# An attention step in which the q and the k projection of the pair after next stand together, ahead of the value product

## The chip, the cores and the metric

One of the cores of a Trainium2 chip runs the whole layer as one program. The engines are TensorE (PE; PEld is its weight load), VectorE (DVE), ScalarE (ACT), GpSimd (POOL) and SyncE (SP, which issues DMAs). The metric is device time in microseconds (us), lower is better.

## The reference

The reference builds 256 image tokens and 128 text tokens of width 192 for each of 8 batches, and applies one attention block and one mixture of experts. Only the attention is touched here:

```python
def _L0_attn_ref(x, w_qkv, w_o):                       # x: layernorm(h), 8 x 384 x 192
    qkv = jnp.einsum('bpv,havn->bhapn', x, w_qkv)      # 12 heads of 64
    q, k, v = (qkv[:, :, 0], qkv[:, :, 1], qkv[:, :, 2])
    scores = jnp.einsum('bhqn,bhkn->bhqk', q, k) / scale
    attn = jax.nn.softmax(scores, axis=-1)
    out = jnp.einsum('bhqk,bhkn->bhqn', attn, v)
    out = out.transpose(0, 2, 1, 3).reshape(b, p, h * n)
    return jnp.einsum('bpi,ij->bpj', out, w_o)
```

## The kernel before, in words

Each engine has its own instruction stream, written out in order; semaphores tie the streams together. Attention runs over 8 batches, and each batch over 6 pairs of heads, p = 0 to 5: 48 steps. The first batch and the last are written out, the six between are a hardware loop. The work is pipelined over three steps. In step p, TensorE does, in this order:

1. `scores` of pair p + 1, parts 0 and 1 (a part is 128 of the 384 query rows; both heads; 6 matmuls a part), into `sbank`;
2. `project(..., 0)`: q of pair p + 2, 5 matmuls of 384 columns, into one bank;
3. `head_pair`: the value product of pair p - 1 (12 matmuls) into one bank, once all the transposed probabilities of the step before are copied out;
4. `scores` of pair p + 1, part 2, which reuses the scores' bank of part 0 once its exponentials are done;
5. `project(..., 1)`: k of pair p + 2, 5 matmuls, into one bank;
6. `transpose_probs`: six groups of three 128 x 128 transposes of pair p, one bank each. They are called T0 to T5 here: T0 is head 0 and T1 head 1 of column block 0, T2 and T3 of block 1, T4 and T5 of block 2.

Some steps have a tail behind the transposes: step 0 the output rows and the values of the batch, step 2 a transpose for the router (`route_transpose`), step 3 the transpose of the next batch's tokens and the router's logits, step 5 the router's ranks.

The banks of points 2, 3, 5 and 6 come from a ring of four (`BankRing`): the n-th fill waits until the fill four before it has been copied out. A step has nine fills: q, value product, k, T0 to T5. So T3 waits for the bank of k, T4 for T0's and T5 for T1's.

The other engines follow in their own order. ACT (line 911 exponentials, 891 and 893 the high parts of q and k, 897 copies of transposes): exponentials of part 0; q; exponentials of part 1; k; T0; exponentials of part 2; T2 to T5. DVE: row maximum of parts 0 and 1 (L1240); inverse sums of part 0 (L1244); low part of q (L1149, which frees q's bank); copy of the value product into `oT` (L1249); inverse of part 1; row maximum of part 2; scaling of part 1 (L1254, two instructions); low part of k (L1152, which frees k's bank); copy of T1 into `pT` (L1259, which frees T1's bank); then what the router wants; inverse and scaling of part 2. The low part of q or k is the projection less its high part, so it comes behind ACT's copy. POOL scales part 0 (L472).

The last batch has no projections in its steps 4 and 5, so 46 steps have them.

Of the kernel before, what the change touches and what calls it, by code (L numbers as in the profile page):

```python
# [27 lines left out]
NPAIR = HEADS // 2  # L28
# [107 lines left out]
def fused_layer_kernel(nc, xp0, xp1, xp2, txt, W0, b0, W1T, b1, W2T, b2, WfT, bf, idx0, idx1, idx2,  # L136
# [10 lines left out]
    with ctx:  # L147
# [385 lines left out]
        def _(pe):  # L533
# [69 lines left out]
            ring = BankRing(pe, g_full, g_free)  # L603
# [112 lines left out]
            qk_made = step_made = ring.mark()  # L716

            def batch(b, route, more, first):
                nonlocal qk_made, step_made

                for p in range(NPAIR):
                    scored = more or p + 1 < NPAIR
                    projected = more or p + 2 < NPAIR
                    if scored:
                        ring.copied(b, qk_made)
                        scores(b, p + 1, 0)
                        scores(b, p + 1, 1)
                    if projected and p == NPAIR - 2:
                        ring.copied(b, step_made)
                    if projected:  # L730
                        project(b, (p + 2) % NPAIR, 0)
                    ring.copied(b, step_made)
                    if first and p == 0:
                        ring.skip()
                    else:
                        head_pair(b, p - 1 if p else NPAIR - 1)
                    pair_made = ring.mark()
                    if scored:
                        scores(b, p + 1, 2)
                    if projected:  # L740
                        project(b, (p + 2) % NPAIR, 1)
                    qk_made = ring.mark()
                    for j in range(MT):
                        for hd in range(2):
                            transpose_probs(b, p, hd, j)
                    if p == 0:
                        if not first:
                            ring.copied(b, pair_made)
                            for m in range(MT):
                                output_rows(b, m)  # L750
                            for m in range(MT):
                                for j in range(2):
                                    values(b, m, j)
                    elif p == 2 and route:
                        for kt in range(2):
                            route_transpose(b, b - 1, kt)
                    elif p == 3:
                        if more:
                            transpose_tokens(b, b + 1)
                        if route:  # L760
                            ring.copied(b, step_made)
                            route_logits(b)
                    elif p == 5:
                        if route:
                            route_rank(b, b - 1)
                        ring.skip(3)
                    step_made = ring.mark()
# [74 lines left out]
        def _(act):  # L842
# [100 lines left out]
            def batch(b, route, more, first):  # L943

                for p in range(NPAIR):
                    scored = more or p + 1 < NPAIR
                    made = more or p + 2 < NPAIR
                    if scored:
                        exp(b, p + 1, 0)
                    if made:  # L950
                        projected(b, p, 0)
                    if scored:
                        exp(b, p + 1, 1)
                    if first and p == 0:
                        seen.skip()
                    else:
                        seen.passed()
                    if made:
                        projected(b, p, 1)
                    probs_copied(b, 0, 0)  # L960
                    if scored:
                        exp(b, p + 1, 2)
                    seen.passed()
                    for j in range(1, MT):
                        for hd in range(2):
                            probs_copied(b, hd, j)
                    if first and p == NPAIR - 2:
                        expert_high(b)
                    if p == 0:
                        if not first:  # L970
                            expert_high(b)
                            for m in range(MT):
                                seen.passed()
                            for m in range(MT):
                                for j in range(2):
                                    values(b, m, j)
                    elif p == 2 and route:
                        copy_rows(b - 1)
                        for kt in range(2):
                            route_transposed(b, kt)  # L980
                    elif p == 3:
                        if more:
                            tokens(b)
                        if route:
                            logits_copied(b)
                    elif p == 5:
                        if route:
                            gap_exp(b - 1)
                            seen.passed()
                        seen.skip(3)  # L990
# [63 lines left out]
        def _(dve):  # L1054
# [256 lines left out]
            def batch(b, route, more, first):  # L1311
                r = b - 1

                for p in range(NPAIR):
                    scored = more or p + 1 < NPAIR
                    made = more or p + 2 < NPAIR
                    if not more and p == NPAIR - 2:
                        dve.engine_nop().then_inc(w_done, 1)
                    if scored:
                        row_max(b, p + 1, 0)  # L1320
                        row_max(b, p + 1, 1)
                    if route and p == 1:
                        route_norm(b, r)
                    if scored:
                        inverted(b, p + 1, 0)
                    if made:
                        projected(b, p, 0)
                    if first and p == 0:
                        seen.skip()
                    else:  # L1330
                        pair_copied(b, p - 1 if p else NPAIR - 1)
                    if scored:
                        inverted(b, p + 1, 1)
                        row_max(b, p + 1, 2)
                        scaled(b, p + 1, 1)
                    if made:
                        projected(b, p, 1)
                    seen.passed()
                    probs_copied(b)
                    if route and p == 2:  # L1340
                        route_rows(r)
                    elif route and p == 4:
                        route_choose(b, r)
                    elif route and p == 5:
                        route_masks(r)
                    if scored:
                        inverted(b, p + 1, 2)
                        scaled(b, p + 1, 2)
                    seen.skip_passed(2 * MT - 2)
                    if first and p == NPAIR - 2:  # L1350
                        for part in range(3):
                            expert_low(b, part)
                    if p == 0:
                        if not first:
                            for m in range(MT):
                                output_added(b, r, m)
                                expert_low(b, m)
                            for m in range(MT):
                                for j in range(2):
                                    values(b, m, j)  # L1360
                    elif p == 2:
                        if route:
                            seen.passed()
                            seen.passed()
                        if more:
                            normalised(b + 1)
                    elif p == 3:
                        if more:
                            tokens(b)
                        if route:  # L1370
                            seen.passed()
                            seen.logits_mark = seen.mark()
                    elif p == 5:
                        if route:
                            route_weights(r)
                            route_slots(b, r)
                        seen.skip(3)
# [178 lines left out]
```

## Time and profile before

| | us |
|---|---|
| median of 3 runs | 924.39 (923.22 to 925.03) |
| the profiled execution, device time | 924.17 |
| its span, first to last instruction | 922.3 |
| attention steps, in the span | about 87 to 631 |

| engine | busy us | share of the span |
|---|---|---|
| PE | 795.1 | 86% |
| DVE | 612.2 | 66% |
| ACT | 511.6 | 55% |
| POOL | 356.3 | 39% |

In the timeline a row is a start, a length, an engine, a line of the kernel, an operation, output<-input, the number of instructions merged into it, and, in brackets, how long the engine was idle just before and what ended that. Starts count from the span's start. Rows of one engine may overlap by a tenth or two of a microsecond, since an instruction starts while the end of the last is still under way.

### The profile page before, as it was taken

To read this page: it belongs to the slowest core of one execution; us is meant where nothing else is said; L and a number is where in the kernel's file an instruction comes from. 1 tells how busy PE (TensorE), PEld (TensorE's weight loads), DVE (VectorE), ACT (ScalarE), POOL (GpSimd) and SP (SyncE) were. 2 spreads that over 40 slices of the span, in tenths; PEclk is the share of its full clock that TensorE was granted. 3 is DMA by queue.
4 is the path that set the end of the run, shared out by engine and by line. 5 is a ranking of instruction groups with operands and counts; after the bars stand their busy time and mean duration, and the time that the engine had idled before them with its cause. 6 is when DMAs were issued, how large, how long until landed. Compare 5 with 4: busy or idle time off the path is not lost.

```text
span 922.3 us, 19152 instructions
## 1 busy us (share of the span) xinstructions
PE 795.1 (86%) x5452; PEld 654.6 (71%) x5453; DVE 612.2 (66%) x1618; ACT 511.6 (55%) x1355; POOL 356.3 (39%) x399
## 2 busy tenths in 40 slices
PE   2648989999999999999999999985089999999994
PEld 1347657767667767667767667654079999999993
DVE  0346876787787787787787787762336666666663
ACT  1315676666666666666665665660056666555551
POOL 6741222325325325325325324323315555444444
PEclk9988999999999999999999999997579999999998
DMA  6504004400400400400400400267748888888882
GB/s 153 118 7 119 1 7 157 163 2 35 162 0 34 162 0 34 162 0 34 162 0 34 162 0 35 103 250 298 225 153 215 216 225 215 218 219 221 225 221 44
DMA packets 46990, 110.51 MB, mean 120 GB/s; under 512 B 6577, under 2 KB 34066, under 8 KB 39442
## 3 DMA queue, kind: packets, MB, share of 16 engines
q0 software_dynamic: 17248, 51.38, 21.3%
q1 hardware_dynamic: 29138, 57.73, 19.1%
q10 hardware_dynamic: 576, 1.06, 0.4%
q8 instruction: 14, 0.23, 0.1%
q14 instruction: 14, 0.11, 0.0%
HBM read 74.27 MB, written 36.05 MB: 120 GB/s over the span
## 4 chain that ended last, share of the span: by engine, by line
PE 60%; DVE 14%; ACT 9%; issue 9%; POOL 5%; DMA 2%; DVEq 1%; POOLq 0%; ACTq 0%; SPq 0%
PE bank L810 12%; PE bank L660 7%; PE sbank L823 7%; PE sbank L640 7%; PE bank L628 6%; PE bank L668 5%; ACT pr L911 5%; PE bank L619 4%; PE bank L651 4%; POOL g L422 3%; DVE pr L1254 3%; PE sbank L824 3%; DVE nmax L1240 3%; ACT pT L897 2%; PE bank L798 2%
## 5 line engine op out<-in xcount | busy, mean ns | idle before, releaser
L472 POOL TENSOR_SCALAR pr<-pr,rinv 128x384 f32<-128x384 f32 x96 | 125.3, 1315 | 312.7 <-DVE rinv L1244 299.8
L911 ACT ACTIVATE pr<-sbank,nmax 128x384 f32<-128x384 f32 x288 | 165.3, 586 | 78.1 <-DVE nmax L1240 77.8
L1240 DVE TENSOR_REDUCE nmax<-sbank 128x2 f32<-128x768 f32 x144 | 133.3, 953 | 17.3 <-PE sbank L640 12.6
L504 POOL DMA_INDIRECT out<-yv,dst x62 | 98.5, 1589 | 114.1 <-DVE yv L1458 97.1
L651 PE MATMUL bank<-ident,pr 128*128 128x128 f32 x864 | 112.7, 276 | 18.8 <-DVE kT L1152 18.0
L1028 ACT ACTIVATE hg<-bank,bi_t 128x256 f32<-128x256 f32 x186 | 78.0, 475 | 87.8 <-PE bank L810 87.7
L651 PEld LDWEIGHTS bank<-ident,pr 128*128 128x128 f32 x864 | 96.5, 141 | 32.4 <-DVE kT L1152 28.9
L810 PE MATMUL bank<-xT,wu 128*128 128x256 f32 x930 | 115.7, 282 | 0.7 <-DVE xT L1432 0.4
L628 PE MATMUL bank<-xb,wq 128*128 128x384 f32 x480 | 112.3, 366 | 2.1 <-DVE xb L1136 1.5
L810 PEld LDWEIGHTS bank<-xT,wu 128*128 128x128 f32 x930 | 109.9, 191 | 5.9 <-issue 4.0
L1442 DVE TENSOR_TENSOR hT<-hg,hT 128x512 fp32r<-128x512 f32 x93 | 61.6, 690 | 78.5 <-ACT hT L1033 78.5
L823 PE MATMUL sbank<-wd,hT 128*128 x372 | 110.3, 365 | 0.8 <-DVE yv L1455 0.8
L640 PE MATMUL sbank<-kT,qT 64*128 64x384 f32 x864 | 102.3, 359 | 7.0 <-ACT pr L911 5.5
L897 ACT ACTIVATE pT<-bank 128x384 f32<-128x384 f32 x240 | 103.3, 509 | 3.6 <-PE bank L651 3.4
L660 PE MATMUL bank<-pT,v 128*64 128x384 f32 x576 | 103.5, 494 | 1.7 <-ACT pT L897 0.9
L640 PEld LDWEIGHTS sbank<-kT,qT 64*128 64x128 f32 x864 | 71.2, 185 | 42.7 <-ACT pr L911 31.4
L628 PEld LDWEIGHTS bank<-xb,wq 128*128 128x128 f32 x480 | 82.5, 195 | 26.0 <-issue 23.2
L824 PE MATMUL sbank<-wd,hT 128*128 x372 | 93.1, 250 | 0.0
L461 POOL DMA_INDIRECT routed_rows<-rows,sloti x48 | 47.2, 983 | 73.6 <-issue 60.1
L1254 DVE TENSOR_SCALAR pr<-pr,rinv 128x384 f32<-128x384 f32 x192 | 74.4, 430 | 1.7
L660 PEld LDWEIGHTS bank<-pT,v 128*64 128x64 f32 x576 | 37.5, 136 | 47.6 <-issue 45.3
L824 PEld LDWEIGHTS sbank<-wd,hT 128*128 128x128 f32 x372 | 71.1, 191 | 0.0
(166 smaller groups left out, 1144.0 us busy)
## 6 DMA issues: line engine op xcount, KB each, us to landing
wu<-up_parts POOLq DMA_DIRECT2D x32, 1152.0 KB, 6.9
up_parts<-up SPq DMA_DIRECT2D x8, 1152.0 KB, 4.1
down_parts<-down SPq DMA_DIRECT2D x8, 1152.0 KB, 6.5
wd<-down_parts SPq DMA_DIRECT2D x1, 9216.0 KB, 27.3
xr<-routed_rows SPq DMA_DIRECT2D x32, 258.0 KB, 3.0
down<-in_WoT SPq DMA_DIRECT2D x8, 576.0 KB, 5.6
up<-in_WiT SPq DMA_DIRECT2D x8, 384.0 KB, 3.5
raw_last<-in_WiT SPq DMA_DIRECT2D x16, 192.0 KB, 4.3
```

The lines of the kernel that those rows point to most:

```text
L472: pool.tensor_scalar(pr[p % 2][:, hd, 0, :], pr[p % 2][:, hd, 0, :], rinv[:, p % 2, 0, hd:hd + 1], None, ALU.mult).then_inc(p_norm, 1)
L628: last = pe.matmul(bank[g][:, 0:SEQ], wq[:, w_, c0:c0 + P], xb[x_][:, kt, :], start=i == 0, stop=i == len(STACKED) - 1)
L640: last = pe.matmul(sbank[:, half + hd, 0:SEQ], qT[p % 2][a][r_, m * P:(m + 1) * P], kT[p % 2][c][r_, :], start=i == 0, stop=i == len(PARTS ...
L651: last = pe.transpose(bank[g][:, m * P:(m + 1) * P], pr[p % 2][:, hd, m, j * P:(j + 1) * P], ident[:])
L660: last = pe.matmul(bank[g][hd * DH:(hd + 1) * DH, 0:SEQ], v[:, j, n * DH:(n + 1) * DH], pT[:, hd, j, :], start=j == 0, stop=j == MT - 1)
L810: last = pe.matmul(HB[q][:, c * BR:(c + 1) * BR], wu[u][:, w_, f * P:(f + 1) * P], xT[u][x_][:, kt, :], start=k == 0, stop=k == len(STACKE ...
L823: pe.matmul(YB[j][:, 0:2 * D], hT[u][0][:, f, j * P:(j + 1) * P], parts, start=f == 0, stop=False)
L824: last = pe.matmul(YB[j][:, 0:D], hT[u][1][:, f, j * P:(j + 1) * P], high, start=False, stop=f == FT - 1)
L897: act.activation(pT[:, hd, j, :], bank[g][:, 0:SEQ], ACT.Copy).then_inc(g_free[g], 1)
L911: act.activation(pr[p % 2][:, hd, m, :], sbank[:, half + hd, 0:SEQ], ACT.Exp, bias=nmax[:, p % 2, m, hd:hd + 1], accum_out=rsum[:, p % 2, ...
L1240: dve.tensor_reduce(nmax[:, p % 2, m, :], sbank[:, half:half + 2, 0:SEQ], AX_X, ALU.max, negate=True).then_inc(s_max, 1)
L1254: dve.tensor_scalar(pr[p % 2][:, hd, m, :], pr[p % 2][:, hd, m, :], rinv[:, p % 2, m, hd:hd + 1], None, ALU.mult).then_inc(v_norm, 1)
```

## The change

The k projection moves from behind part 2 of the scores to right behind the q projection. The mark `qk_made`, by which the next step's scores wait for the projections' copies, moves with it. On ACT only the ring's count changes places: k's copy and the bank of the value product swap, and the order of ACT's instructions stays. On DVE the low part of k moves from behind the scaling of part 1 to right behind the low part of q, ahead of the copy of the value product. The ring's order becomes q, k, value product, T0 to T5: T3 now waits for the value product's bank. No instruction is added or removed.

```diff
 (TensorE)
                     if projected:
-                        project(b, (p + 2) % NPAIR, 0)
+                        for j in range(2):
+                            project(b, (p + 2) % NPAIR, j)
+                        qk_made = ring.mark()
                     ring.copied(b, step_made)
...
                         head_pair(b, p - 1 if p else NPAIR - 1)
                     pair_made = ring.mark()
                     if scored:
                         scores(b, p + 1, 2)
-                    if projected:
-                        project(b, (p + 2) % NPAIR, 1)
-                    qk_made = ring.mark()
                     for j in range(MT):
...
 (ScalarE)
                     if scored:
                         exp(b, p + 1, 1)
+                    if made:
+                        projected(b, p, 1)
                     if first and p == 0:
                         seen.skip()
                     else:
                         seen.passed()
-                    if made:
-                        projected(b, p, 1)
                     probs_copied(b, 0, 0)
...
 (VectorE)
                     if made:
                         projected(b, p, 0)
+                        projected(b, p, 1)
                     if first and p == 0:
                         seen.skip()
                     else:
                         pair_copied(b, p - 1 if p else NPAIR - 1)
                     if scored:
                         inverted(b, p + 1, 1)
                         row_max(b, p + 1, 2)
                         scaled(b, p + 1, 1)
-                    if made:
-                        projected(b, p, 1)
                     seen.passed()
                     probs_copied(b)
```

## Rows read from the trace of the kernel before

**Rows 1.** The page, busy time, share and instructions of each engine.
```profile
PE 795.1 (86%) x5452; PEld 654.6 (71%) x5453; DVE 612.2 (66%) x1618; ACT 511.6 (55%) x1355; POOL 356.3 (39%) x399
```

**Rows 2.** The page's costliest groups: busy us, mean ns | idle before, its releaser.
```profile
L651 PE MATMUL bank<-ident,pr 128*128 128x128 f32 x864 | 112.7, 276 | 18.8 <-DVE kT L1152 18.0
```

**Rows 3.** Timeline of PE, an ordinary step (step 4) and the next one's start.
```profile
334.81 1.15 PE L628 MATMUL bank<-xb,wq 128*128 128x384 f32 x5
335.89 2.16 PE L660 MATMUL bank<-pT,v 128*64 128x384 f32 x12
...
341.01 1.20 PE L651 MATMUL bank<-ident,pr 128*128 128x128 f32 x9 [0.19 <-DVE kT L1152]
342.14 1.16 PE L640 MATMUL sbank<-kT,qT 64*128 64x384 f32 x10
```

**Rows 4.** Timeline of DVE in the same step.
```profile
338.09 0.56 DVE L1249 COPY oT<-bank 128x384 f32<-128x384 f32 x1 [0.50 <-PE bank L660]
...
338.81 0.96 DVE L1240 TENSOR_REDUCE nmax<-sbank 128x2 f32<-128x768 f32 x1
...
340.40 0.56 DVE L1152 TENSOR_TENSOR kT<-bank,kT 128x384 fp32r<-128x384 f32 x1
340.87 0.55 DVE L1259 COPY pT<-bank 128x384 f32<-128x384 f32 x1
```

**Rows 5.** Timeline of PE: products of the projections' size, back to back (values).
```profile
79.47 2.88 PE L619 MATMUL bank<-wq,xb 128*128 128x384 f32 x15
```

**Rows 6.** Timeline of PE, last batch, step 4, which has no projections.
```profile
612.38 1.86 PE L651 MATMUL bank<-ident,pr 128*128 128x128 f32 x15
614.98 0.55 PE L651 MATMUL bank<-ident,pr 128*128 128x128 f32 x3 [0.74 <-DVE pT L1259]
```

**Rows 7.** Timeline of DVE, step 3 of a loop batch, then step 5's row maximum.
```profile
327.06 0.56 DVE L1149 SCALAR_TENSOR_TENSOR qT<-bank,qT 128x384 fp32r<-128x384 f32 x1 [0.21 <-ACT qT L891]
327.53 0.55 DVE L1249 COPY oT<-bank 128x384 f32<-128x384 f32 x1
328.18 0.17 DVE L1244 RECIPROCAL rinv<-rsum 128x2 f32<-128x2 f32 x1
328.28 0.96 DVE L1240 TENSOR_REDUCE nmax<-sbank 128x2 f32<-128x768 f32 x1
...
347.41 0.96 DVE L1240 TENSOR_REDUCE nmax<-sbank 128x2 f32<-128x768 f32 x1
```

**Rows 8.** Timeline of ACT, step 3, then the end of step 5's part 1.
```profile
326.53 0.49 ACT L891 ACTIVATE qT<-bank 128x384 fp32r<-128x384 f32 x1
...
327.93 0.22 ACT L911 ACTIVATION_READ_ACCUMULATOR pr<-sbank,nmax 128x1 f32 x1
...
329.52 0.58 ACT L911 ACTIVATE pr<-sbank,nmax 128x384 f32<-128x384 f32 x1
...
330.63 1.73 ACT L897 ACTIVATE pT<-bank 128x384 f32<-128x384 f32 x4
...
346.74 0.22 ACT L911 ACTIVATION_READ_ACCUMULATOR pr<-sbank,nmax 128x1 f32 x1
```

**Rows 9.** Timeline of PE, step 3: T3 to T5 and the tail's transposes.
```profile
330.53 1.20 PE L651 MATMUL bank<-ident,pr 128*128 128x128 f32 x9 [0.82 <-DVE kT L1152]
331.57 0.82 PE L611 MATMUL bank<-ident,xnb 128*128 128x128 f32 x6
```

**Rows 10.** Timeline of PE: the tails of step 2 and of step 5.
```profile
321.67 0.86 PE L676 MATMUL bank<-ident,rows 128*96 128x128 f32 x6 [0.88 <-DVE rows L1184]
...
351.31 0.40 PE L691 MATMUL bank<-msum,tri 128*128 128x24 f32 x2 [0.49 <-DVE pre L1211]
```

**Rows 11.** Timeline of PE, first batch, step 5, behind its longest idle time.
```profile
139.32 1.31 PE L640 MATMUL sbank<-kT,qT 64*128 64x384 f32 x6 [3.05 <-ACT pr L911]
```

**Rows 12.** Stretches: us, PE, PEld, DVE, ACT, POOL busy, granted clock, DMA share, GB/s.
```profile
139.30:142.30 3.00, 2.98 (x11) 2.48 (x12) 2.68 (x7) 1.47 (x5) 2.46 (x2) 0.51 1.04 436
322.46:333.56 11.10, 10.28 (x79) 7.93 (x78) 9.32 (x25) 8.10 (x24) 2.47 (x2) 1.00 0.00 0
```

## The prediction

> **What bounds the kernel now.** I read the page first: PE is the busiest engine over the span [rows 1]. Then the costliest groups: within attention PE stands still mainly in front of the transposes, until DVE has made the low part of k, 18.0 us in all [rows 2]. That is the wait at T3, which fills the bank that k left, and it is all that the edit can remove. Then one step at a time in the timelines. In an ordinary step (1 and 4) PE runs without a gap to T2, waits 0.19 us, and finishes T3 to T5 [rows 3]. On DVE, what ends that wait is a chain: row maximum of part 2 (338.81), scaling of part 1, low part of k (340.40), then T3 on PE at 341.01 [rows 3, 4]. The row maximum begins as soon as PE has part 2 of the scores. So in this place the step is bound by a loop through both engines: PE up to the scores of part 2, DVE's three pieces, and PE's last three transposes.
>
> **The change, part by part.** No instruction is added or taken away, and no DMA or queue of SP or POOL is touched; what counts is who waits for whom.
>
> *The wait that goes.* T3 now needs the bank of the value product, which DVE copies before it looks at part 2 at all. So T3 doesn't wait; nor does T4, whose bank ACT frees before its last exponentials.
>
> *The wait that comes.* T5 needs T1's bank, and DVE's copy of T1 still stands behind the row maximum and the scaling. Before, this was hidden: the copy began 0.47 us behind the low part of k [rows 4], and T5 came two groups behind T3. The trace shows the new wait in one place already. Step 4 of the last batch has no projections, so its scores of part 2 lead straight into the transposes, as they all will now. There 15 transposes run, and the last three wait 0.74 us for DVE's copy into `pT` [rows 6]. Behind that wait PE holds everything that follows in its queue: T5, the tail, the next step's scores.
>
> *An ordinary step.* k now stands ahead of the value product, so the value product, part 2 of the scores and DVE's chain begin later by five matmuls. Back to back 15 such products take 2.88 us, so five take 0.96 us [rows 5]; from q's start to the value product's it is 1.08 us [rows 3], which has a change of line in it. I take 0.96, as q and k follow each other in one kind, and keep 1.08 as the bound. On DVE the copy of T1 takes the slot of the low part of k, at nearly the same length (0.55 for 0.56 us [rows 4]). So T5 starts where T3 started, plus 0.96. Behind T5's start there is one group where there were three: two groups less. A group is 0.33 to 0.37 us (15 transposes in 1.86 us, with or without the last one's tail [rows 6]); two are 0.68, bounds 0.66 to 0.74. The step grows by 0.96 - 0.68 = **0.28 us**, bounds 0.96 - 0.74 = 0.22 and 1.08 - 0.66 = 0.42. The low part of k itself costs nothing here: DVE is idle for 0.50 us ahead of `oT` [rows 4], this grows by 0.96, and 0.56 fits. It only just does, as ACT's high part of k has to wait for the exponentials of part 1. If that cover is gone, up to 0.56 us is added.
>
> *Step 3, where the cover is gone.* DVE comes late to this step, since it normalises the next batch's tokens at the end of step 2. Here the inverse of part 1 (328.18) follows ACT's exponentials of part 1, which end with the row at 327.93, by 0.25 us [rows 7, 8], and the row maximum follows at 328.28. After the change two more pieces stand between: ACT's high part of k at about 328.02, DVE's low part 0.53 later (as for q: 326.53 to 327.06 [rows 7, 8]), then the `oT` copy 0.47 later and the inverse 0.47 later again (327.06 to 327.53 [rows 7]): 329.49, which is 1.31 later. The row maximum of part 2, the scaling and T1's copy shift by 1.31, T5 starts at 330.53 + 1.31 = 331.84 [rows 9], and the tail could start 1.04 - 0.68 = 0.36 later, 0.63 us later than now. But ACT is then late too: its exponentials of part 2 start when the row maximum ends, at 328.28 + 1.31 + 0.97 = 330.56 in place of 329.52, so its four copies (0.41 to 0.43 apart) begin 1.04 later than 330.63 [rows 8]. The tail needs the banks of T2, T3 and T4. By T2's, at 331.67 + 0.49 + 0.05 = 332.21, it begins 0.64 late; by the copies behind it, its third fill waits a little more. I take **0.78 us** for the step; with no more than an ordinary step's price it would be 0.28.
>
> *Step 0* enters with DVE behind in the same way, for the router's slots; its output rows wait only for T2's bank at first: **0.70 us** by the same chain (0.64 to 0.78).
>
> *Step 2.* Its tail waits for DVE's `rows`, which follow T1's copy [rows 10]. That copy now begins 0.96 - 0.47 = **0.49 us** later.
>
> *Steps 4 and 5.* Step 4's router work on DVE also follows T1's copy, so DVE enters step 5 0.49 late where PE is 0.28 late. There the inverse of part 1 could stand at 346.74 + 0.25 = 346.99 [rows 8]; now it stands at 346.99 + 0.49 + 1.31 = 348.79, the row maximum at 348.89 in place of 347.41 [rows 7], 1.48 later, and the copy of T1 1.48 - 0.47 = 1.01 later. The ranks of the tail wait for DVE's masks behind that copy [rows 10]. Both steps together: **1.01 us**. Step 1 is ordinary: 0.28.
>
> *The sum.* A loop batch: 0.70 + 0.28 + 0.49 + 0.78 + 1.01 = 3.26 us; six of them 19.6. The first batch and the four steps of the last that have projections, by the same prices, are five ordinary steps at 0.28 less 0.12 for the one that has no value product (1.3), one step with `rows` (0.49), and three late ones at 0.5 to 0.7 (1.85); the first batch's step 5 stands 3.05 us for ScalarE anyway [rows 11] and counts as nothing. Together 3.6. Total 23.2 us. The time that goes (18.0) is inside this: each step's price is the new wait less the old. Later stages only shift, as the router and the experts start from the end of attention. Against the profiled execution: 924.17 + 23.2 = **947.4 us**; that execution is 0.22 below the median of the runs, so nothing is to be corrected. 0.2% of the kernel, about what a measurement can tell from no change, is 1.8 us.
>
> **The rivals.**
> - *The late steps cost no more than ordinary ones*, because DVE does the low part of k in time there too. Then 46 x 0.28 = 12.9 us: **937 us**. For it: ACT's high part of k is short. Against it: both pieces stand in program order in front of the `oT` copy, and in step 3 nothing on DVE is idle around it [rows 7].
> - *The wait goes and none comes (faster).* If T1's copy were done by the time that T4 has run, all of 18.0 us [rows 2] is gained: **906 us**. It decides at the point where the row maximum of part 2, the scaling and the copy take less than T0 to T4, five groups or 1.7 us from the end of the scores. Against it: in the ordinary step the row maximum alone is 0.96 us long and T3 starts 2.20 us behind its start [rows 3, 4], and rows 6 show PE waiting.
> - *The clock falls as well.* PE's idle time in steps 0 and 3 grows from 0.82 [rows 9] to some 1.6 us. After 3.05 us of standing still the granted clock was 0.51, the lower of the two levels (1.2 GHz), for 3.0 us [rows 11, 12], about 1.5 us lost. Thirteen such steps: 20 us more, **967 us**. Against it: the stretch with 0.82 us of idle time was granted 1.00, that is 2.4 GHz [rows 12]. The Trainium skill, "TensorE: Matmul & The Clock Gate", section "A second HAM failure mode: psum-queue depth-cycling", describes a kernel that cycled through PSUM banks, and in which short idles of the PE between groups of matmuls were enough to make its clock swing between both levels. By that rule this would be the outcome; the trace so far does not bear it out, since the kernel before already idles once in each step in just this way, at 1.00.
> - *Nothing measurable*, the new wait being as long as the old one everywhere: **924 us**. That needs five matmuls to be as short as two groups of transposes, and their bounds (0.96 and 0.74) are apart.
>
> **How the numbers follow.** The forecast, slower by some 23 us: 0.72. Late steps at the ordinary price: 0.13. Clock as well: 0.05. Nothing measurable: 0.04. Faster: 0.06. Slower than 0.2%: 0.72 + 0.13 + 0.05 = 0.90. The range takes in the forecast with its bounds (46 steps at up to 0.14 more would be 6 us, and late steps can wait for further copies) and the 937 case with its own (46 x 0.06 below it, 3 us): 933 to 957. Outside are the clock, the gain and no change, 0.15 in all.
>
> **What would show it.** In the changed kernel's groups, the idle time of L651 ended by DVE `kT` should be gone, and in its place one ended by DVE `pT` L1259, some 35 to 45 us in all, with 15 transposes before it and three behind. An ordinary step should last about 8.86 us in place of 8.58 (333.56 to 342.14), step 3 about 11.9, and the low part of k should stand in front of `oT` on DVE. The forecast is wrong if T5 doesn't wait, or if the wait appears but the row maximum of part 2 is not later than now, counted from the step's start; it is wrong in size if step 3's row maximum comes less than 1.3 us later.

## The result, and the profile after

The changed kernel takes 944.09 us (median of 4 runs, 940.66 to 945.67) against 924.29 us before (4 runs): a ratio of 1.021, 95% interval 1.018 to 1.024. It is 19.8 us slower; 947.4 was forecast. The profiled execution took 945.67 us, 21.5 more than that of before.

From the page of the changed kernel, engines and the costliest group of transposes, to be held against [rows 1, 2]:

```profile
PE 800.5 (85%) x5452; PEld 656.1 (70%) x5453; DVE 607.7 (64%) x1618; ACT 515.2 (55%) x1355; POOL 350.5 (37%) x399
...
L651 PE MATMUL bank<-ident,pr 128*128 128x128 f32 x864 | 119.2, 282 | 33.5 <-DVE pT L1258 31.3
```

The instructions are the same. Of the 18.0 us that PE waited for the low part of k, 2.2 are left, all in the first batch, and 31.3 us of waiting for DVE's copy of T1 (now line 1258) stand in their place. The timeline of PE shows where, in step 3 and then in step 4 (start, length, group, idle before):

```profile
330.89 1.33 PE L640 MATMUL sbank<-kT,qT 64*128 64x384 f32 x12
332.15 2.01 PE L628 MATMUL bank<-xb,wq 128*128 128x384 f32 x10
334.10 2.16 PE L660 MATMUL bank<-pT,v 128*64 128x384 f32 x12
336.18 0.80 PE L640 MATMUL sbank<-kT,qT 64*128 64x384 f32 x6
336.91 2.04 PE L651 MATMUL bank<-ident,pr 128*128 128x128 f32 x15
340.12 0.55 PE L651 MATMUL bank<-ident,pr 128*128 128x128 f32 x3 [1.17 <-DVE pT L1258]
340.73 0.85 PE L611 MATMUL bank<-ident,xnb 128*128 128x128 f32 x6
...
342.84 1.32 PE L640 MATMUL sbank<-kT,qT 64*128 64x384 f32 x12
344.09 2.01 PE L628 MATMUL bank<-xb,wq 128*128 128x384 f32 x10
346.03 2.16 PE L660 MATMUL bank<-pT,v 128*64 128x384 f32 x12
...
351.09 0.55 PE L651 MATMUL bank<-ident,pr 128*128 128x128 f32 x3 [0.38 <-DVE pT L1258]
351.56 0.61 PE L640 MATMUL sbank<-kT,qT 64*128 64x384 f32 x4
```

Ten projection matmuls now run together, 15 transposes follow part 2 of the scores, and T5 waits: 0.38 us in the ordinary step, 1.17 in step 3. T3 waited 0.19 and 0.82 before [rows 3, 9]. DVE in the same two steps, in the order that the change gives it:

```profile
336.99 0.56 DVE L1151 TENSOR_TENSOR kT<-bank,kT 128x384 fp32r<-128x384 f32 x1 [0.95 <-ACT kT L892]
337.46 0.55 DVE L1248 COPY oT<-bank 128x384 f32<-128x384 f32 x1
337.93 0.16 DVE L1243 RECIPROCAL rinv<-rsum 128x2 f32<-128x2 f32 x1
338.00 0.94 DVE L1239 TENSOR_REDUCE nmax<-sbank 128x2 f32<-128x768 f32 x1
338.85 0.74 DVE L1253 TENSOR_SCALAR pr<-pr,rinv 128x384 f32<-128x384 f32 x2
339.51 0.55 DVE L1258 COPY pT<-bank 128x384 f32<-128x384 f32 x1
...
348.95 0.96 DVE L1239 TENSOR_REDUCE nmax<-sbank 128x2 f32<-128x768 f32 x1
...
350.48 0.55 DVE L1258 COPY pT<-bank 128x384 f32<-128x384 f32 x1
```

In step 3 the row maximum of part 2 begins behind the low part of k, the value product's copy and the inverse, which touch each other; T5 follows the end of T1's copy by 0.06 us.

Step lengths, from one start of parts 0 and 1 of the scores to the next, in stretches at full clock (us):

| step | 0 | 1 | 2 | 3 | 4 | 5 | a batch |
|---|---|---|---|---|---|---|---|
| before | 20.19 | 8.72 | 10.32 | 11.10 | 8.58 | 10.10 | 69.0 |
| changed | 20.94 | 8.76 | 10.65 | 11.95 | 8.72 | 10.66 | 71.7 |
| difference | 0.75 | 0.04 | 0.33 | 0.85 | 0.14 | 0.56 | 2.67 |
| forecast | 0.70 | 0.28 | 0.49 | 0.78 | 1.01 for 4 and 5 | | 3.26 |

Six loop batches at these lengths make 16.0 us; as they ran, 16.5. From the first scores of step 0 in the first batch (86.99 and 86.96) to the output rows at the end of attention it is 538.5 us before and 557.7 us now, 19.2 more, so the first and the last batch add 2.7. The other 2.3 us of this execution lie behind attention, mostly among the experts, which the change doesn't touch (stretch from the first expert block to the end, after and then before):

```profile
690.93:944.00 253.07, 236.36 (x1802) 230.84 (x1802) 149.50 (x374) 139.83 (x312) 116.76 (x92) 0.97 0.77 195
```

```profile
671.14:922.30 251.16, 235.00 (x1802) 228.94 (x1802) 149.70 (x374) 139.91 (x312) 116.96 (x92) 0.97 0.78 197
```

The median run is 1.6 us below the profiled one, so I take these 1.9 us for a property of that execution, which is not shown; why the runs of the changed kernel spread over 5 us wasn't looked into.

### The profile page after: what moved, and what is told of

Its sections match the earlier page's. It is cut to its first block, busy times and chain, and to the rows that moved or that the text cites. A ratio compares the mean times of both kernels' runs of the same rounds, so it can differ in the third digit from the quotient of the medians.

```text
span 944.0 us, 19146 instructions
## 1 busy us (share of the span) xinstructions
PE 800.5 (85%) x5452; PEld 656.1 (70%) x5453; DVE 607.7 (64%) x1618; ACT 515.2 (55%) x1355; POOL 350.5 (37%) x399
## 3 DMA queue, kind: packets, MB, share of 16 engines
q10 hardware_dynamic: 576, 1.06, 0.4%
## 4 chain that ended last, share of the span: by engine, by line
PE 54%; DVE 19%; ACT 9%; issue 8%; POOL 5%; DMA 3%; DVEq 1%; POOLq 0%; SPq 0%; ACTq 0%
PE bank L809 12%; PE sbank L822 7%; PE bank L660 6%; PE bank L628 6%; PE sbank L640 5%; ACT pr L910 5%; PE bank L668 5%; PE bank L619 4%; DVE nmax L1239 4%; DVE pr L1253 4%; POOL g L422 3%; PE sbank L823 3%; DVE pT L1258 2%; PE bank L651 2%; PE bank L797 2%
## 5 line engine op out<-in xcount | busy, mean ns | idle before, releaser
L472 POOL TENSOR_SCALAR pr<-pr,rinv 128x384 f32<-128x384 f32 x96 | 119.7, 1257 | 335.9 <-DVE rinv L1243 323.1
L651 PE MATMUL bank<-ident,pr 128*128 128x128 f32 x864 | 119.2, 282 | 33.5 <-DVE pT L1258 31.3
L651 PEld LDWEIGHTS bank<-ident,pr 128*128 128x128 f32 x864 | 93.3, 142 | 60.4 <-DVE pT L1258 42.5
L628 PE MATMUL bank<-xb,wq 128*128 128x384 f32 x480 | 99.2, 354 | 2.0 <-DVE xb L1135 1.5
L1253 DVE TENSOR_SCALAR pr<-pr,rinv 128x384 f32<-128x384 f32 x192 | 72.0, 417 | 1.7
L823 PEld LDWEIGHTS sbank<-wd,hT 128*128 128x128 f32 x372 | 71.1, 191 | 0.0
L822 PEld LDWEIGHTS sbank<-wd,hT 128*128 128x128 f32 x372 | 69.9, 188 | 1.0 <-issue 1.0
```

The lines of the kernel that those rows point to most:

```text
L472: pool.tensor_scalar(pr[p % 2][:, hd, 0, :], pr[p % 2][:, hd, 0, :], rinv[:, p % 2, 0, hd:hd + 1], None, ALU.mult).then_inc(p_norm, 1)
L628: last = pe.matmul(bank[g][:, 0:SEQ], wq[:, w_, c0:c0 + P], xb[x_][:, kt, :], start=i == 0, stop=i == len(STACKED) - 1)
L651: last = pe.transpose(bank[g][:, m * P:(m + 1) * P], pr[p % 2][:, hd, m, j * P:(j + 1) * P], ident[:])
L822: pe.matmul(YB[j][:, 0:2 * D], hT[u][0][:, f, j * P:(j + 1) * P], parts, start=f == 0, stop=False)
L823: last = pe.matmul(YB[j][:, 0:D], hT[u][1][:, f, j * P:(j + 1) * P], high, start=False, stop=f == FT - 1)
L1253: dve.tensor_scalar(pr[p % 2][:, hd, m, :], pr[p % 2][:, hd, m, :], rinv[:, p % 2, m, hd:hd + 1], None, ALU.mult).then_inc(v_norm, 1)
```

## The experiments

**T1's copy ahead of the scaling (e1_copy_first).** The piece in DVE's chain that T5 doesn't need is moved behind its copy:

```diff
                         row_max(b, p + 1, 2)
-                        scaled(b, p + 1, 1)
                     seen.passed()
                     probs_copied(b)
+                    if scored:
+                        scaled(b, p + 1, 1)
```

> The changed kernel, with DVE's copy of T1 ahead of the scaling of part 1. Theory A (T5 waits for DVE's copy of T1, which stands behind the row maximum and the scaling): the copy comes some 0.65 us earlier, so T5's wait falls to about 0 in ordinary steps (0.38 to 0.43 in the changed kernel) and to about 0.5 in steps 0 and 3 (1.17). The time falls by less than the waits: in steps 0 and 3 the tail then waits for ACT's copy of T2 at nearly the same moment, and the ends of steps 2 and 5 hang on DVE's router pieces, which come no earlier. About 0.4 us in step 1, 0.1 to 0.2 in steps 0 and 3, nothing in the others: some 0.7 us a batch, 939 us against 944. Rival B (the early k projection itself is what costs, through the later value product): T5's wait shrinks, but another wait of the same length appears, 943 to 945.

Measured: 952.06 us, ratio to the kernel before 1.0294 (1.0275 to 1.0314), slower than the change itself. The page's group of transposes says that the wait is as theory A has it:

```profile
L651 PE MATMUL bank<-ident,pr 128*128 128x128 f32 x864 | 111.7, 280 | 7.9 <-DVE pT L1258 5.3
```

31.3 us of waiting fell to 5.3. At full clock the steps are 20.2, 8.12, 10.78, 11.96, 8.12 and 11.26 us, 70.4 in all, 1.2 less than in the changed kernel; steps 4 and 5 together are 19.38 as there, since their end hangs on DVE's router pieces. The 20.2 is an exception, though: only the first loop batch has it, where no router work of the batch before stands on DVE ahead of step 0; f3 below shows 21.0 for the others. So theory A is right on the ordinary steps and wrong on the time. The loss is in stretches like this one (PE, end of step 2 to step 4):

```profile
330.30 0.86 PE L676 MATMUL bank<-ident,rows 128*96 128x128 f32 x6 [1.72 <-DVE rows L1183]
...
339.66 0.55 PE L651 MATMUL bank<-ident,pr 128*128 128x128 f32 x3 [0.51 <-DVE pT L1258]
340.94 0.84 PE L611 MATMUL bank<-ident,xnb 128*128 128x128 f32 x6 [0.73 <-ACT pT L896]
...
343.04 2.02 PE L640 MATMUL sbank<-kT,qT 64*128 64x384 f32 x12
344.99 2.85 PE L628 MATMUL bank<-xb,wq 128*128 128x384 f32 x10
```

Twelve scores take 2.02 us in place of 1.32, ten projections 2.85 in place of 2.01. The stretch view of the same kernel (us, busy times of PE, PEld, DVE, ACT, POOL, granted clock, DMA share, GB/s):

```profile
343.00:348.00 5.00, 5.00 (x26) 4.24 (x27) 2.93 (x5) 2.44 (x9) 1.27 (x2) 0.66 0.00 0
...
156.00:560.00 404.00, 375.37 (x2440) 290.42 (x2439) 297.78 (x787) 245.81 (x693) 129.56 (x180) 0.95 0.18 66
```

PE was busy throughout 343 to 348 at a mean clock of 0.66, a mixture of its two levels. The idle times that stayed sit in the tails of steps 2, 3 and 5. In every second loop batch the fall comes at the start of step 4, as here, and in the others at the start of step 3 (12.49 in place of 11.96 us); a second fall lengthens step 0 in all but the first (21.5 to 22.8 us).

**The same, with TensorE kept busy (f3_copy_first_busy).** Transposes that nobody reads fill those idle times. They add no wait and take none away.

```diff
+            def keep_busy(g, n):
+                for _ in range(n):
+                    pe.transpose(bank[g][:, SEQ:SEQ + P], ident[:], ident[:])
...
                 g = ring.fill(b)
+                keep_busy(g, 3 if p in (3, 5) and (hd, j) == (0, 2) else 4 if p in (0, 3) and (hd, j) == (1, 2) else 0)
                 for m in range(MT):
...
-                pe.wait_ge(r_ln, r + 1)
                 g = ring.fill(b)
+                keep_busy(g, 11 if kt == 0 else 0)
+                pe.wait_ge(r_ln, r + 1)
...
-                pe.wait_ge(r_masks, r + 1)
                 g = ring.fill(b)
+                keep_busy(g, 9)
+                pe.wait_ge(r_masks, r + 1)
```

> e1_copy_first (T1's copy ahead of the scaling of part 1), in which TensorE does 34 transposes a batch of the identity into unused columns of a bank that it already holds, where it stood idle: 11 ahead of the wait in the tail of step 2, 9 in that of step 5, 3 or 4 before T4 or T5 in steps 0, 3 and 5. They compute nothing that is read. Theory C (e1 lost its gain to the granted clock, which fell behind the longer idle times at these places): the clock is 1.00 throughout the loop, step 4 lasts 8.1 us in every batch and step 0 some 20.2; the loop batch is 70.4 us or a little more, the time some 936 us against 952 for e1. Rival D (the slow stretches come from something else, such as the DMA or the order): they stay, and the time is 950 us or above.

Measured: 939.05 us, ratio 1.0165 (1.0148 to 1.0182): 13.0 us less than e1, with more work. The stretch view, step 4 of a batch and then the loop:

```profile
337.99:346.13 8.14, 8.14 (x60) 5.90 (x59) 5.96 (x13) 4.82 (x15) 2.46 (x2) 1.00 0.00 0
...
156.00:560.00 404.00, 389.60 (x2709) 302.02 (x2709) 305.27 (x807) 252.84 (x718) 132.33 (x182) 1.00 0.18 66
```

The clock is 1.00 throughout, and step 4 lasts 8.11 to 8.14 us in every loop batch, where e1 had 8.12 in some and 9.63 to 9.65 in others. Theory C holds, D falls. It is 3 us above the expectation: at a clock of 1.00 step 0 takes 20.0 us in the first loop batch and 21.0 to 21.3 in the other five, and a batch some 71.2. So with the clock at its upper level, taking away nearly all of T5's wait gives back 5 us of the 19.8; in the steps with a tail other waits stand in its place.

**DVE not late in step 3 (e2_norm_early).**

```diff
 (VectorE, step 2)
-                        if more:
-                            normalised(b + 1)
 (VectorE, step 0, between the values)
+                                if more and m == 0:
+                                    normalised(b + 1)
```

> The changed kernel, with DVE's normalisation of the next batch's tokens taken from the end of step 2 to the values of step 0, where DVE stands idle. Theory A (step 3 is the dearest because DVE enters it late, so that k's two copies lengthen the chain to the row maximum of part 2): T5's wait in step 3 falls from 1.17 to about 0.4, the step from 11.95 to about 10.8 us; some 1.1 us a batch, 936 us. Rival B (DVE's lateness has no part in it; the new order costs this in step 3 whatever DVE did before): no change, 944, and T5 still waits over 1 us in step 3.

Measured: 943.35 us, ratio 1.0191 (1.0163 to 1.0218). Step 3 lasts 10.97 us in place of 11.95 (10.8 expected), and T5's wait in it is that of an ordinary step:

```profile
335.92 1.86 PE L651 MATMUL bank<-ident,pr 128*128 128x128 f32 x15
338.17 0.55 PE L651 MATMUL bank<-ident,pr 128*128 128x128 f32 x3 [0.39 <-DVE pT L1258]
```

So DVE's lateness is what made step 3 dear, as theory A has it. But the time hardly moved: step 0 lasts 20.9 us in one loop batch and 21.5 to 22.9 in most others, and the clock over 156 to 560 us is 0.97.

**T1's copy on ScalarE (e3_copy_on_scalar).**

```diff
 (ScalarE)
                     probs_copied(b, 0, 0)
+                    probs_copied(b, 1, 0)
                     if scored:
                         exp(b, p + 1, 2)
-                    seen.passed()
 (VectorE)
                     seen.passed()
-                    probs_copied(b)
+                    seen.passed()
```

> The changed kernel, with T1 copied by ACT, right behind T0, ahead of its exponentials of part 2, instead of by DVE. Theory A: T5 doesn't wait at all, in any step, and DVE has 0.47 us less to do in each: step 1 gains 0.4, step 2's tail 0.5, steps 4 and 5 together about 0.9, steps 0 and 3 little, since their tails wait for ACT's copy of T2; some 2 us a batch, 929 us. Rival B: another wait takes T5's place, 943 to 945. Rival C (ACT becomes the bound, as its exponentials of part 2 start up to 0.4 us later): the gain stays under 5 us, 939 or more, with waits for ACT's copies in front of L651 or L660.

Measured: 945.99 us, ratio 1.0241 (1.0207 to 1.0274). T5 waits no more, and steps 1 and 4 last 8.11 us. The batch at full clock is 70.2 us, 1.5 less than in the changed kernel (2 were expected), and steps 0 and 3 now wait 1.4 us for ACT in front of their tails. Again slow stretches (step 4 up to 10.65 us, a mean clock of 0.97 over the loop) take more than the gain. Rival B is wrong for the ordinary steps: no other wait of T5's length appeared there. Rival C's waits for ACT are there, but only in front of the tails.

**The old order, scaling last (e4_old_order_scaling_last).**

```diff
                         row_max(b, p + 1, 2)
-                        scaled(b, p + 1, 1)
                     if made:
                         projected(b, p, 1)
                     seen.passed()
                     probs_copied(b)
+                    if scored:
+                        scaled(b, p + 1, 1)
```

> The kernel before, with the low part of k and the copy of T1 ahead of the scaling of part 1 on DVE; TensorE's order as before. Tells what T3's wait hung on there. If on DVE's chain of row maximum, scaling and low part of k alone: the 0.19 us in ordinary steps goes as well as most of the 0.82 and 0.70 in steps 3 and 0, 18.0 us of wait fall to under 5, some 912 us. If in ordinary steps ACT's copy of k, behind PE's own projection, ends at the same moment as the scaling did: 0.15 to 0.2 us stay in each ordinary step and only the late steps gain, some 1 us a batch, 917 us.

Measured: 935.86 us, ratio 1.011 (1.009 to 1.013). L651's wait for `kT` fell from 18.0 to 8.6 us, since steps 0 and 3 wait 0.19 us too. The ordinary steps last 8.58 us and T3 still waits 0.19 in each: of the two readings the second holds there. DVE now stands idle where the scaling was, and the low part of k starts 1.59 us behind the row maximum's start, exactly as before (342.12 here, 338.81 and 340.40 in [rows 4]):

```profile
343.71 0.56 DVE L1152 TENSOR_TENSOR kT<-bank,kT 128x384 fp32r<-128x384 f32 x1 [0.63 <-ACT kT L893]
```

ACT's copy of k, behind PE's own projection, ends just when the scaling did, so DVE's chain was one of two equal bounds in the kernel before. The time was forecast wrongly: I had overlooked that the router's pieces now stand behind the scaling (steps 2 and 5 grow by 0.65 and 0.62 us), and slow stretches come on top (step 0 up to 22.9 us).

**The value product's copy ahead of the low part of k (f4_pair_first).** One half of the change on DVE undone.

```diff
-                        projected(b, p, 1)
+                        k_copied, k_bank = highs.next(b), seen.passed()
...
                         pair_copied(b, p - 1 if p else NPAIR - 1)
+                    if made:
+                        dve.wait_ge(hi_done, k_copied)
+                        dve.tensor_tensor(kT[p % 2][1][:], bank[k_bank][:, 0:SEQ], kT[p % 2][0][:].bitcast(F32),
+                                          ALU.subtract).then_inc(g_free[k_bank], 1)
```

> The changed kernel, with DVE's copy of the value product put back ahead of the low part of k. Theory A (in steps 0, 3 and 5 the inverse of part 1 comes late because k's two copies and the value product's copy stand behind one another in front of it; in ordinary steps all three fit under PE's value product): steps 0 and 3 lose 0.47 us (20.94 to 20.5, 11.95 to 11.5) and step 5 up to as much; ordinary steps gain some 0.25, since the low part of k then stands between the value product's end and the row maximum (8.74 to 9.0). 0.5 to 0.7 us a batch in sum, 940 us, the same within a few us. Rival B (the order of these two on DVE is of no weight): every step as in the changed kernel.

Measured step by step, theory A to a tenth in these: step 3 11.48 (11.5 expected), step 0 20.4 (20.5), ordinary steps 8.99 (9.0). But step 5 gains nothing (10.66), and step 2 grows by 0.27 like an ordinary one, so a batch at full clock is 71.5 us, 0.2 less than in the changed kernel and not 0.5 to 0.7. T5 in step 2 and in step 3:

```profile
327.74 0.55 PE L651 MATMUL bank<-ident,pr 128*128 128x128 f32 x3 [0.66 <-DVE pT L1258]
...
338.90 0.55 PE L651 MATMUL bank<-ident,pr 128*128 128x128 f32 x3 [0.85 <-DVE pT L1258]
```

Its time is 952.66 us, ratio 1.0297 (1.0227 to 1.0367), not 940. In the profiled execution loop batches two to four run at 1.00, and slow stretches come in the next two. The four runs go by the clock: 943.5 us at a mean of 0.959 over the span, 951.8 to 957.2 at 0.950 to 0.943.

**The kernel before, normalisation early (f2_before_norm_early).** The edit of e2 on the kernel before.

> The kernel before, with the normalisation of the next batch's tokens moved from the end of step 2 to the values of step 0. Theory A: T3's wait in step 3 falls from 0.82 to about 0.2 us, the step from 11.10 to about 10.5; 0.6 us a batch, 920 us. Theory C: the same step lengths, but slow stretches appear behind other idle times, as in e2, and take the gain: 924 us or more.

Measured: 923.98 us, ratio 0.9994 (0.9983 to 1.0004): no difference. T3's wait in step 3 did fall to 0.20 us, but the tail then waits for ACT's copies, and step 3 lasts 10.94 us (10.5 expected, 11.10 before):

```profile
329.76 1.20 PE L651 MATMUL bank<-ident,pr 128*128 128x128 f32 x9 [0.20 <-DVE kT L1152]
331.13 0.84 PE L611 MATMUL bank<-ident,xnb 128*128 128x128 f32 x6 [0.18 <-ACT pT L897]
```

**Towards a faster version (f1, g1, g2, h1, h2).** f1 is the changed kernel with e1's and e2's edits, and with the router's `rows` and masks right behind T1's copy, ahead of the scaling.

```diff
                     probs_copied(b)
+                    if route and p == 2:
+                        route_rows(r)
+                    elif route and p == 5:
+                        route_masks(r)
+                    if scored:
+                        scaled(b, p + 1, 1)
```

> The changed kernel with three moves on DVE: T1's copy ahead of the scaling of part 1, the router's rows and masks (steps 2 and 5) right behind that copy, and the normalisation of the next batch in step 0. Theory A (DVE's chain behind the row maximum of part 2 is all that PE waits for): a loop batch of 20.2 + 8.1 + 10.1 + 10.5 + 8.1 + 10.6 = 67.6 us against 69.0 in the kernel before, some 914 us. Theory C (idle time that is gathered in few places costs the clock): slow stretches as in e1, 1.5 to 2.5 us each, up to two in a batch, 925 to 935 us.

934.71 us, ratio 1.0102 (1.0074 to 1.013). Steps 1, 2, 4 and 5 are as expected (8.12, 10.12, 8.11, 10.6), step 3 is 10.97 (10.5 expected). Step 4 lasts 9.6 us in four of the six loop batches: theory C. Step 0 lasts 21.6 in nearly all, but that is not the clock's doing: the fourth loop batch has 21.57 at a granted clock of 1.00, the others 21.4 to 21.8 at 0.92 or 0.93. The 20.2 that was expected came from e1's first loop batch.

g1 has ACT copy T2 and T3 ahead of the exponentials of part 2 in the steps with a tail:

```diff
                     probs_copied(b, 0, 0)
+                    early = p in (0, 2, 3, 5)
+                    if early:
+                        seen.passed()
+                        for hd in range(2):
+                            probs_copied(b, hd, 1)
                     if scored:
                         exp(b, p + 1, 2)
...
```

> f1_router_first, with ACT's copies of T2 and T3 ahead of its exponentials of part 2 in the steps that have a tail (0, 2, 3 and 5). Theory A (in f1 the tails of steps 0, 3 and 5 wait 0.6 to 0.7 us for ACT's copy of T2, which stands behind those exponentials): these waits go, step 0 about 19.6, step 3 about 10.3, step 5 about 10.0 us (f1: 20.2 at full clock, 10.97, 10.6); a loop batch of some 66.3 us against 69.0 in the kernel before, 905 us if the clock stays at 1.00. Theory C: slow stretches of 1.3 to 2.5 us come again behind the waits that are left in steps 2 and 5 (about 1 us each): up to 15 us more, 905 to 920.

926.04 us, ratio 1.0012 (1.0000 to 1.0024). 8.7 us less than f1, but not the 905 to 920 expected: step 3 takes 11.1 us (10.3 expected), as its logits wait for T4's copy, step 5 stays at 10.6, and step 0 at 20.7 to 21.1 behind the first loop batch's 19.5. There the clock is 0.92, but g2 and h1 show the same length at 1.00.

g2 adds transposes as in f3, only where PE still stood idle: 8 in step 2, 3 and 6 in step 5.

> g1_copies_early, with 8 transposes of the identity into unused columns ahead of the wait for the router's rows in step 2, and 3 and 6 in step 5, where TensorE would stand idle. Theory C: granted clock 1.00 throughout the loop, every batch of one length within 0.2 us, 905 us; the gain over g1 is what g1 loses to slow stretches. Theory A alone: no gain over g1, or up to 0.3 us a batch lost where the added transposes are longer than the wait.

924.24 us, ratio 0.9994 (0.9980 to 1.0007). Step 0 lasts 20.7 to 20.8 us in four of the six loop batches (19.8 and 21.1 in the first two), but step 4 is still slow in two (9.62 and 9.66 us), behind the wait for T4's copy that is left in step 3. The gain over g1 is 1.8 us, and the expected 905 is far off.

h1 lets ACT copy T4 early too in step 3:

```diff
+                    if p == 3:
+                        probs_copied(b, 0, 2)
                     if scored:
                         exp(b, p + 1, 2)
...
```

> g2_copies_early_busy, with T4 also copied ahead of ACT's exponentials of part 2 in step 3. There PE still waits 0.83 us in front of the router's logits, and the slow stretches that g2 shows lie right behind that wait. Theory A: step 3 goes from 11.12 to about 10.3 us, some 5.5 us in all; with theory C the slow stretches in step 4 go too (two of 1.5 us): 916 to 919 us, below the kernel before.

918.13 us, ratio 0.9928 (0.9912 to 0.9945): faster than both kernels. Its steps are 20.78, 8.12, 10.05, 10.01, 8.51 and 10.57 us, 68.0 a batch, and its clock in the loop is 1.00:

```profile
156.00:550.00 394.00, 384.53 (x2666) 296.70 (x2665) 309.10 (x826) 259.39 (x736) 138.89 (x184) 1.00 0.19 67
```

h2 is the kernel before with the same moves on DVE and ACT.

> The kernel before (k projected behind part 2 of the scores), with all the moves on DVE and ACT that h1 has and no added transposes: T1's copy, the low part of k and the router's pieces ahead of the scaling of part 1, the normalisation in step 0, ACT's copies of T2, T3 and in step 3 T4 ahead of the exponentials of part 2. Tells whether the moved projection is what lets h1 gain. If the moved projection has a part in it: ordinary steps stay at 8.58 us here against 8.12, since T3 waits 0.19 us for k behind PE's own projection, and the time is 918 to 922 with the clock at 1.00. If not: equal to h1 or below it, 916 us.

923.93 us, ratio 0.9984 (0.9972 to 0.9997), its ordinary steps 1 at 8.58 us, a batch at 68.4, and its clock at 1.00 in the loop. So the moved projection is worth something once the waits behind it are cleared: 5.8 us between h2 and h1. In the profiled executions attention takes 538.3 us in h2 and 532.0 in h1, and all that follows 297.4 in both. Of these 6.3 us, 3.3 lie in the six loop batches (1.6 in the first alone), 0.8 in the first batch and 2.2 in the last. h1 has added transposes and h2 has none; both run at 1.00 in the loop, so there the difference is not the clock's.

## Why the forecast held, and where its steps missed

**The wait that goes, the wait that comes.** T5's wait for `pT` came as forecast, in all 46 steps with projections, beside the one that had it already. The size was 31.3 us where 35 to 45 were expected. T3's wait for `kT` went, but the prediction overlooked that k's bank now goes to T2: a ring of four that is filled with q, k, value product, T0, T1, T2 gives T2 the bank of k. In the loop the low part of k is done in time for it. In the first batch T2 waits in three steps, 2.2 us in all, here in step 5:

```profile
143.04 2.18 PE L651 MATMUL bank<-ident,pr 128*128 128x128 f32 x9 [0.88 <-DVE kT L1151]
```

The row that carried the forecast was the last batch's step 4 [rows 6]. e1 and e3, which take T5's wait away by two different routes, bring the ordinary steps down to 8.12 us, which shows that it is this chain there; step 3 stays at 11.95 in both.

**The ordinary step: 0.28 forecast, 0.14 and 0.04 measured.** The term "five matmuls take 0.96 us" was too large. It came from 15 products of another line, with the end of the last [rows 5]; from start to start they are 0.94 a five. In the changed kernel the value product starts 1.94 us behind q, where it was 1.08 [rows 3], so k adds 0.86; why its five take less is not shown. T1's copy also starts 0.06 us sooner behind the row maximum (1.53 us) than the low part of k did (1.59). 0.86 - 0.06 - 0.66 for two groups is the 0.14 of step 4. Step 1 was not the ordinary step that the prediction took it for: T3 waited 0.34 us there, as the scaling of part 1 was longer than in step 4, and it is no longer so (PE and DVE before, then DVE after):

```profile
311.00 1.20 PE L651 MATMUL bank<-ident,pr 128*128 128x128 f32 x9 [0.34 <-DVE kT L1152]
```

```profile
309.53 0.95 DVE L1254 TENSOR_SCALAR pr<-pr,rinv 128x384 f32<-128x384 f32 x2
```

```profile
318.47 0.78 DVE L1253 TENSOR_SCALAR pr<-pr,rinv 128x384 f32<-128x384 f32 x2
```

In the kernel before, POOL's scaling of part 0 still ran beside it (307.48 to 309.94); in the changed kernel it had ended by then (318.01). That is a possible reason for the 0.95; it was not tried.

**Step 3: 0.78 forecast, 0.85 measured.** The row maximum of part 2 shifts by 1.29 us against the step's start (5.82 to 7.11), 1.31 forecast; by the letter of the prediction's last sign (less than 1.3) that is a miss in size, by 0.01. T1's copy is 0.1 sooner behind it, and the tail starts 0.73 us later, 0.64 forecast; whether ACT's copy of T2 or T5 itself ends last there is not shown, as they are within 0.1 us of each other. e2 and f4 show the two parts of it: without DVE's lateness the step falls by 0.98 us, and with the value product's copy out of the chain by 0.47, the very term in the sum. **Step 0**: 0.70 forecast and 0.75 measured; f4 takes 0.5 from it in the same way.

**Step 2: 0.49 and 0.33; steps 4 and 5: 1.01 and 0.70.** Mis-sized by the same 0.96, which enters the first once and the second through step 4, and by the 0.06 to 0.08 at each copy.

**The sum** for attention was 23.2 us and is 19.2: 16.5 where 19.6 were forecast in the loop, 2.7 where 3.6 were in the first and the last batch. About half of what a loop batch lacks (0.3 of 0.59 us) is the five matmuls' price, 0.1 in each of steps 1, 2 and 4; the rest is T1's copy, which comes sooner behind the row maximum, most of all in step 1 (0.18). It is luck that the time is nearer than its terms: 2.3 us behind attention in the profiled execution, which nobody forecast, hide part of the error.

**The rivals.** "Late steps at the ordinary price" falls with the 0.85, 0.75 and 0.56. "No new wait" falls with the 31.3, and "Nothing measurable" with the 19.8. "The clock falls as well" didn't come true in the loop of the changed kernel (stretches of the changed kernel: first batch, step 5 and what follows; the loop):

```profile
143.00:148.60 5.60, 5.24 (x25) 4.07 (x25) 4.26 (x10) 2.75 (x8) 0.33 (x1) 0.50 0.72 247
156.50:572.00 415.50, 380.40 (x2569) 287.45 (x2570) 310.02 (x824) 259.75 (x736) 132.59 (x184) 1.00 0.18 64
```

The one fall is in the first batch's step 5, where the kernel before had it too, for 3.0 us [rows 11, 12]; here it lasts 5.6 and reaches into step 0 of the first loop batch (21.4 us in place of 20.9). The prediction counted this place as nothing. But the argument that I set against this rival, that such idle times already run at 1.00, was not worth what I took it for: the same loop with the same kind of idle times, in e1, e2 and f1, did fall.

## What to carry to other kernels

When a bank ring is reordered, look for the next consumer that a bank hangs on, not only for the wait that goes: here the wait moved from T3 to T5 (and k's own bank to T2), and the price was the shift of the chain less the work that still ran behind it. Price such a shift from starts of rows, and of the very same products; those of another line were 0.08 us dearer in five, and a merged row's length has its end in it besides. And when PE's waits are taken away one by one, look at the granted clock of every stretch, as a shorter step and a slower clock can cancel, and at one batch that isn't like the others before a step's length is taken from it.

## What the runs showed of the hardware

PE's clock fell behind idle times that were each far shorter than the 3.05 us of [rows 11]. In e1 none of those ahead of the fall at 343 us was longer than 1.72 us, with 0.51 and 0.73 behind it, and the next stretch ran partly at 1.2 GHz (mean 0.66). The place of the fall changes from batch to batch: in e1 it is step 4 (9.63 to 9.65 us) and step 3 (12.49) by turns, and the changed kernel, with idle times of 1.06 and 1.17 us, stays at 2.4 GHz. 34 transposes a batch that compute nothing brought the clock in the loop from 0.95 to 1.00 and the time from 952.06 to 939.05 us. The Trainium skill, "TensorE: Matmul & The Clock Gate", section "A second HAM failure mode: psum-queue depth-cycling", describes such short idles between groups of matmuls that swing the clock; e1, e2 and f1 agree with it, the changed kernel's own loop does not. What decides between the two is left open by these runs.
